# Encoder layer on 8 cores: weights and rows loaded in the opening, bands used five slots behind their scores, shared bank scheduled anew

## The diff under test

Three things, all in the order of work; no instruction of the computation is altered.

1. **Loads.** w1 (whole, 1.05 MB), w0, `wo` and the rows of sequences 2 and 3 are five DMAs issued by SP ahead of the first slot, behind the zero margins. w0 lands in the `ffn` buffers as before, w1 in the half of `prob`'s second buffer that nobody has written yet. The 26 issues within the slots go. POOL splits w1 first, two experts a slot in slots 0 to 3, then w0, one a slot in slots 4 to 11. ACT waits for the first 16 split steps before the exponentials of slot 8, which are the first to write that buffer.
2. **Bands.** LB goes from 4 to 5, and FFN_SLOT from 27 to 28. The contexts and all `POST` jobs, which count from LB, come one slot later; slot 27 has no expert half and its scores still go to the other bank pair; behind the last score slot there is one more slot with an expert half.
3. **Shared bank.** `PRE` and `FIRST` place the jobs anew, so that nearly every slot has at most one. Before, slots 16 and 32 had two (`STACK2` and `ROWS_T`); now `STACK2` and `STACK3` come in slots 15 and 16 and `ROWS_T` in slot 17, `VALUES` of a sequence shares slots 25 and 41 with `STACK0`, and the projection comes in slots 19 and 35 instead of 24 and 40.

```diff
-LT, LB = 1, 4
-
-PRE = {"SUMS": -42, "NORM": -36, "ROWS_T": -31, "PROJECT": -16, "HI": -13, "LO": -12, "STACK0": -10, "STACK1": -8,
-       "SPREAD0": -6, "SPREAD1": -4, "VALUES": -2, "STACK2": 0, "STACK3": 4, "SPREAD2": 6, "SPREAD3": 8}
-FIRST = {("SUMS", 1): 2, ("NORM", 1): 8, ("ROWS_T", 1): 14, ("VALUES", 0): 2}
+LT, LB = 1, 5
+
+PRE = {"SUMS": -38, "NORM": -34, "ROWS_T": -30, "PROJECT": -26, "HI": -24, "LO": -22, "STACK0": -14, "VALUES": -13,
+       "STACK1": -8, "SPREAD0": -6, "SPREAD1": -4, "STACK2": -2, "STACK3": 0, "SPREAD2": 8, "SPREAD3": 10}
+FIRST = {("SUMS", 1): 1, ("NORM", 1): 6, ("ROWS_T", 1): 14, ("PROJECT", 1): 16, ("HI", 1): 18, ("LO", 1): 20,
+         ("VALUES", 1): 19, ("STACK0", 1): 22, ("VALUES", 0): 2, ("STACK2", 0): 0, ("STACK3", 0): 4}
...
-FAR_T, FAR_P = 10, 12
-W_SLOT = (2, 10, 18)
-X_SLOT = (5, 9)
-
-FFN_SLOT = 27
+FAR_T, FAR_P = 6, 12
+W_SLOT = {1: (0, 2), 0: (4, 1)}
+
+FFN_SLOT = 28
...
-        stage = ffn[:, :, :].rearrange("p j t -> p (j t)")
         boot = prob[:, 1, :, :, :].rearrange("p n x k -> p (n x k)")
+        stage = (ffn[:, :, :].rearrange("p j t -> p (j t)"), boot[:, UH * S:UH * S + NE * HID])
...
+            for i, w in ((1, w1), (0, w0)):
+                sp.dma_start(stage[i].rearrange("p (n h) -> p n h", n=NE), w.rearrange("n e h -> e n h")).then_inc(s_stage[i], 16)
+            sp.dma_start(wo_sb[:, :, :, :], wo.rearrange("n (m p) e -> p n m e", p=P)).then_inc(s_wo_in, 16)
+            for b in range(2, NB):
+                sp.dma_start(resid[:, b, :, :], x_v[b]).then_inc(s_x[b], 16)
...
-                for i, w in enumerate((w0, w1)):
-                    e = slot - W_SLOT[i]
-                    if 0 <= e < NE:
-                        if i == 1:
-                            sp.wait_ge(s_part, 2 * (e + 1))
-                        sp.dma_start(stage[:, HID * e:HID * e + HID], w[e]).then_inc(s_stage[e], 16)
-                e = slot - W_SLOT[2]
-                if 0 <= e < NE:
-                    sp.dma_start(wo_sb[:, e, :, :], wo[e].rearrange("(m p) d -> p m d", p=P)).then_inc(s_wo_in, 16)
-                if slot in X_SLOT:
-                    b = 2 + X_SLOT.index(slot)
-                    sp.dma_start(resid[:, b, :, :], x_v[b]).then_inc(s_x[b], 16)
...
-                for i in range(2):
-                    e = slot - 2 - W_SLOT[i]
-                    if 0 <= e < NE:
-                        split_weights(i, e)
+                for i, (first, each) in W_SLOT.items():
+                    for e in range(each * (slot - first), each * (slot - first + 1)):
+                        if 0 <= e < NE:
+                            split_weights(i, e)
...
                 if slot == UH:
+                    act.wait_ge(s_part, 2 * NE)
                     act.wait_ge(s_e[1], 8)
```

More of the change, by code:

```diff
@@ L208, in layer_program @@
         s_id, s_small, s_wqkv, s_sel, s_ekw = (sem(n) for n in ("s_id", "s_small", "s_wqkv", "s_sel", "s_ekw"))
-        s_stage = [sem(f"s_stage{e}") for e in range(NE)]
+        s_stage = [sem(f"s_stage{i}") for i in range(2)]
         s_part, s_wo_in = sem("s_part"), sem("s_wo_in")
@@ L384, in split_weights @@
             def split_weights(i, e):
-                k = NE * i + e
-                landed = stage[:, HID * e:HID * e + HID]
-                gp_.wait_ge(s_stage[e], 16 * (i + 1))
+                k = NE * (1 - i) + e
+                landed = stage[i][:, HID * e:HID * e + HID]
+                gp_.wait_ge(s_stage[i], 16)
                 gp_.tensor_copy(w01_hi[:, i, e, :], landed).then_inc(s_part, 1)
@@ L611, in output @@
                 if j == 0:
-                    pe.wait_ge(s_wo_in, 16 * NE)
+                    pe.wait_ge(s_wo_in, 16)
                 else:
```

## What the kernel has to compute

```python
x = x + attention(layernorm(x))          # 16 heads of 8 features
#   idx  = clip(k - q, -64, 64) + 64
#   score = q . k / sqrt(8) + q . rel_emb_k[idx] / sqrt(8);  attn = softmax(score)
#   ctx  = attn @ v + sum_k attn[q, k] * rel_emb_v[idx]
#   then ctx @ W_out + b_out;  q, k, v = x @ W_qkv + b_qkv
x = x + experts(layernorm(x))            # 8 experts, hidden 256
#   top 2 of 8 gate logits, softmax over the two -> weights (0 for the others)
#   output = sum_e weights[e] * ((silu(x @ w0[e]) * (x @ w1[e])) @ wo[e])
```

## The kernel as it stood

| | us |
|---|---|
| median of 3 runs | 287.15 |
| lowest, highest | 284.46, 287.81 |
| profiled execution | 284.18 |
| span of its slowest core (7) | 282.3 |
| spans of cores 0 to 6 | 279.0, 275.7, 277.7, 275.2, 277.5, 274.0, 279.0 |

### One profiled run, no edit

How to read it: one execution, slowest core, us unless ns; L and a number is a source line. 1 busy time by engine, 2 the same in 40 slices (tenths; PEclk the granted TensorE clock), 3 DMA queues, 4 the chain that set the end, 5 groups by cost and what they waited for, 6 DMA issues and landing times.

```text
span 282.3 us, 8920 instructions; the slowest of 8 cores (274.0 to 282.3 us)
## 1 busy us (share of the span) xinstructions
PE 249.6 (88%) x3470; PEld 212.0 (75%) x3470; DVE 174.4 (62%) x422; ACT 143.6 (51%) x321; POOL 89.2 (32%) x159
## 2 busy tenths in 40 slices
PE   6668677979977689999999999999999999989894
PEld 2446466757756577988989898989888878879893
DVE  3977635474754744835666777457567563388884
ACT  1426445445644525666565766675756664223120
POOL 3616465599932005633131045332220120010000
PEclk9968979799999957999999999999999999999999
DMA  6302576765556451332324142523243433000000
GB/s 122 103 14 56 134 154 142 159 140 124 127 122 146 90 138 38 86 87 61 97 64 93 50 100 65 113 61 94 68 85 74 103 81 81 2 0 3 19 2 19
DMA packets 44345, 23.40 MB, mean 83 GB/s; under 512 B 8848, under 2 KB 44048, under 8 KB 44304
## 3 DMA queue, kind: packets, MB, share of 16 engines
q1 hardware_dynamic: 44304, 22.84, 35.2%
HBM read 13.19 MB, written 9.63 MB: 81 GB/s over the span
## 4 chain that ended last, share of the span: by engine, by line
PE 67%; DMA 13%; DVE 8%; SPq 5%; issue 3%; ACT 2%; POOL 0%; DVEq 0%; ACTq 0%; POOLq 0%
PE o_b L617 10%; PE pt_b L539 7%; DMA pscr<-prob 7%; PE s_b L527 6%; PE h_b L603 5%; DMA prel<-pscr 5%; PE rt_b L576 5%; SPq L302 4%; PE s_b L518 4%; PE rt_b L552 4%; PE h_b L605 4%; PE h_b L604 4%; PE lx_b L470 2%; PE rt_b L579 2%; DVE nmax L965 2%
## 5 line engine op out<-in xcount | busy, mean ns | idle before, releaser
L965 DVE TENSOR_REDUCE nmax<-s_b 128x2 f32<-128x512 f32 x51 | 35.2, 690 | 49.2 <-PE s_b L527 49.0
L812 ACT ACTIVATE prob<-s_b,nmax 128x256 f32<-128x256 f32 x102 | 42.8, 472 | 35.7 <-DVE nmax L965 35.6
L380 POOL TENSOR_TENSOR pm<-pT,tri 128x256 f32<-128x256 f32 x32 | 23.4, 732 | 100.5 <-ACT pT L820 83.5
L820 ACT ACTIVATE pT<-pt_b 128x512 f32<-128x512 f32 x64 | 38.3, 599 | 22.0 <-PE pt_b L539 20.4
L366 POOL TENSOR_TENSOR a<-qk,head 128x256 fp32r<-128x256 f32 x56 | 32.7, 615 | 29.9 <-ACT qk L753 29.9
L539 PE MATMUL pt_b<-small_sb,prob 128*128 128x128 f32 x256 | 40.8, 284 | 0.0
L552 PE MATMUL rt_b<-small_sb,prel 128*128 128x128 f32 x128 | 26.1, 287 | 13.9 <-DMA prel<-pscr 13.9
L617 PE MATMUL o_b<-wo_sb,ffn 128*128 128x128 f32 x256 | 34.2, 276 | 3.5 <-DVE resid L1057 3.4
L617 PEld LDWEIGHTS o_b<-wo_sb,ffn 128*128 128x128 f32 x256 | 31.3, 191 | 4.5 <-DVE ffn L1046 3.7
L539 PEld LDWEIGHTS pt_b<-small_sb,prob 128*128 128x128 f32 x256 | 32.0, 148 | 0.2
L603 PE MATMUL h_b<-xw_hi,w_hi 128*128 128x256 f32 x100 | 32.1, 321 | 0.0
(11 more groups left out here) (155 smaller groups left out, 483.3 us busy)
## 6 DMA issues: line engine op xcount, KB each, us to landing
prel<-pscr SPq DMA_DIRECT2D x128, 64.0 KB, 2.3
pscr<-prob SPq DMA_DIRECT2D x32, 160.0 KB, 2.2
pscr<-prob SPq DMA_DIRECT2D x16, 128.0 KB, 1.9
ffn<-w SPq DMA_DIRECT2D x16, 128.0 KB, 3.1
pscr<-prob SPq DMA_DIRECT2D x16, 96.0 KB, 2.0
wo_sb<-wo SPq DMA_DIRECT2D x8, 128.0 KB, 3.3
resid<-x SPq DMA_DIRECT2D x4, 128.0 KB, 3.7
out<-resid SPq DMA_DIRECT2D x4, 128.0 KB, 2.0
```

The source lines that it names most:

```text
L812: f(prob[:, u % 2, n, g2, :], logits(slot)[:, g2, 0:S], ACT.Exp, bias=nmax[:, slot % 2, g2:g2 + 1], scale=1.0).then_inc(s_exp, 1)
L820: f(pT[:, hu % 2, hp, :, :, :, :].rearrange("p x c h q -> p (x c) h q"), PT[:, :].rearrange("p (a q h) -> p a h q", a=NG * NC, h=GH), ACT. ...
L965: V.tensor_reduce(nmax[:, slot % 2, :], logits(slot)[:, :, 0:S], AX.X, ALU.max, negate=True).then_inc(s_mx, 1)
```

## Forecast, written ahead of the run

The first 100 us were taken as bound by the probabilities' DRAM trip, the rest by PE. An ordinary core's terms gave 267.7, plus 2.5 for the slowest core, 1.9 and 1 of allowances: 273 us, range 265 to 281.

## On the chip

The kernel now needs 3.6% less time.

The changed kernel has a median of 272.98 us (four runs, 272.51 to 273.37), beside 285.8 us of the kernel before (four runs, three of them those of the table above): ratio 0.9637, 95% interval 0.956 to 0.9714, so 3.6% faster. The other two of the kernel before have a mean of 283.2, and 273.0 is 0.964 of it; the 4.9% that was forecast was counted from a base 4 us too high. A later repetition (`e14_after_again`) gave 272.05 us and 0.9611 [0.952, 0.9702]. The profiled execution took 272.51 us, for a span of 270.7 us on core 2; the eight spans are 268.0 to 270.7.

What follows compares the result with a forecast made beforehand.

Steps and rivals of the forecast that it cites:

- slack arithmetic: Band data against PE's need, slots 3 to 27: 1.5 us short per pair at LB 4, 1.0 spare at LB 5.
- Bank schedule: PE's waits for the shared bank: moved jobs may remove some or add others; 0, between -2 and +2 us.
- Slots 3 to 27: Stretch without experts: 62.5 us on an ordinary core, 2.6 per slot; bounds 50 and 77.
- The clock credit: PE in slots 3 to 27: with less waiting, half of the missing 7% of 60 busy us returns, 2 us.
- The opening flood: Loads moved to the opening: 3.4 MB queued until 19 to 25 us, issue free; charge 0.7 us, bounds 0 and 3.
- flood: Rival: opening loads at 140 GB/s end at 34, first bands come at about 40; 282 us, no change; chance 0.07.
- The split on POOL: w1 split done by 38.3 us, 1 us before slot 8's exponentials; charge nothing, bounds 0 and 3.
- Landings near 2.2 in the first stretch: Sign in the next profile: pscr stores land in near 2.2 us; without weight traffic, 2.0 instead of 3.0.
- Slowest core: Whole span: an ordinary core takes 267.7 us, the slowest is allowed 2.5 more, giving 270.2.
- More than the wait: Rival: slots bound also by DVE and ACT order, settling at 2.9 us each; 280 us; chance 0.15.
- PE's floor: Rival: waits gone and full clock, 2.35 us per slot; 265 us; chance 0.16.
- SP's serial turn: Rival: store, landing, four loads and next store on SP become the bound, slower; 299 us; chance 0.04.

Runs made afterwards that it cites:

- e14_after_again: The changed kernel itself, unaltered, measured once more beside other runs on the same chip: 272.05 us, ratio 0.961 to the kernel before.
- e1_bands_alone: The kernel before with only LB 4 to 5 and FFN_SLOT 27 to 28, loads and bank schedule old: 294.87 us, ratio 1.040.
- e2_loads_alone: The changed kernel with LB = 4, FFN_SLOT = 27 and the old bank schedule, so only the loads are new: 280.96 us, ratio 0.991.

## Review

### Why the prediction was right or wrong, point by point

- **What bounds the first stretch (right).** The trip of the probabilities did. As a mean over the cores its waits went from 9.4 to 3.6 us, 2.3 in the repetition. The slack arithmetic (short by 1.5 us per pair at LB 4, 1.0 to spare at LB 5) named the right part and had its size too high. Its check against the trace, 18 us beside 16.3, rests on a miscount: the 16.3 of the earlier trace rows takes in the weight loads of line 552 and so has the first of the waits twice, once for a weight load (2.4 us) and once for the matmul behind it. PE itself waited 13.9 us on core 7, in 7 of 12 pairs, and 9.4 as a mean. Core 7 before, 25 to 103 us:

```profile
PE rt_b L552 <- DMA prel<-pscr: 13.9, 7, 2.8
```

- **The step that failed: "Bank schedule", "0, between -2 and +2".** Its working looked at the waits of the trace before and asked whether moved jobs would add or remove some. It did not ask what the old schedule would do under the new LB, nor the new under the old. Measured: without its bank schedule the change ends at 293.3 and with it at 273.0 us; this part, on which I put nothing, is worth 20 us beside LB = 5, and minus 15 beside LB = 4. The sum came out well because both parts change together; by the same arithmetic `e1_bands_alone` was expected at 275 to 278 us and took 294.9. That the forecast time held is in this part luck.
- **Slots 3 to 27 (a size was off).** The sum had 62.5 for an ordinary core and 0.7 for the opening; measured 66.4 (65.0 to 68.9 on the eight cores), in the repetition 65.0. Two terms were mis-sized. The late landings, 1.5 put back, and the 0.7 for the opening are together 2.2; measured 3.6 and 2.3 us of waits. And the stretch without any wait for `prel` was taken as 61.0; taking the waits off the means gives 66.4 - 3.6 = 62.8 and 65.0 - 2.3 = 62.7, 1.8 above. With LB = 6, less 0.2 and the mean of 2.3 for the build, it is 62.9. The prediction had two values, core 7's 77.1 - 16.3 = 60.8 and core 5's 64.2, or 62.2 with the clock's 2 taken off; its 61.0 lies by the former, which was the wrong one to go by. PE's own waits of 13.9 leave 63.2 on core 7, and the eight cores before give 73.8 - 9.4 = 64.4. From 64.4, less the clock's 2 and plus 2.2 of waits, the sum would have been 64.6.
- **The clock credit (right in size).** 2 us were expected back of PE's 60 busy. As means over the cores, PE's busy time in slots 3 to 27 fell from 60.5 to 59.1 us, in the repetition to 57.9: 1.4 and 2.6 came back, with the granted clock at 0.96 and 0.98 instead of 0.93. The forecast asked for 0.96 or more; five cores had it, three had 0.94 or 0.95. By the table it came with the loads and the bands together: with the bands and the bank's schedule alone the clock stayed at 0.93. Windows of core 0, and one of core 1, show that a wait can be followed by the lower level and need not be:

```profile
30.00:38.00 8.00, 5.48 (x82) 4.26 (x81) 5.46 (x9) 5.12 (x12) 7.62 (x14) 0.97 0.60 133
...
38.00:47.00 9.00, 8.40 (x117) 6.85 (x118) 3.44 (x7) 3.39 (x7) 8.60 (x16) 0.65 0.44 78
...
47.00:56.00 9.00, 8.84 (x156) 6.88 (x159) 5.49 (x10) 5.77 (x13) 5.36 (x10) 1.00 0.43 104
...
38.00:47.00 9.00, 7.98 (x150) 6.69 (x151) 4.75 (x10) 3.99 (x8) 8.60 (x16) 1.00 0.44 83
```

  PE on core 0 idled for 2.5 of the 8 us to 38, most of it in the one wait of 2.35 us for the first late band. For the next 9 us the clock was 0.65. Core 1 idled for 2.7 of the same 8 us, in a wait of 2.68 us, and its clock stayed at 1.00 (last row). The waits on the two cores:

```profile
38.01 0.66 PE L547 MATMUL rt_b<-small_sb,prel 128*128 128x128 f32 x2 [2.35 <-DMA prel<-pscr]
...
38.25 0.41 PE L547 MATMUL rt_b<-small_sb,prel 128*128 128x128 f32 x2 [2.68 <-DMA prel<-pscr]
```

  The lower clock cost core 0 some 2 us: from the maximum of slot 8 to that of slot 9 it took 4.2 us where core 1 took 2.3. The slot after it takes 4.2 to 4.5 on every core, whatever the clock. What decides whether the clock falls behind such a wait is open.

  The Trainium skill (TensorE: Matmul & The Clock Gate, Part 1) says that sustained activity releases the throttled clock. The trace agrees in direction only. By that rule alone all 7% of PE's time would have come back, some 4 us; 1.4 and 2.6 did. And on core 2 PE was busy for 9.00 of 9.00 us from 18 to 27 us while the clock stayed at 0.50 (first row of the windows above).
- **The opening flood (price 0.7, right in size; "their issue costs nothing" only by luck).** w1 landed in 9.8 us on core 0 and 11.1 on core 2, w0 in 12.9 and 13.5; 19 to 25 us was the forecast for the end. SP's timeline on core 0:

```profile
6.45 0.47 SPq L288 DMA_DIRECT2D prob<-w  x1
...
6.96 2.64 SPq L288 DMA_DIRECT2D ffn<-w  x1
...
9.82 1.65 SPq L289 DMA_DIRECT2D wo_sb<-wo  x1
...
11.51 8.66 SPq L291 DMA_DIRECT2D resid<-x  x2
...
21.08 6.38 SPq L299 DMA_DIRECT2D pscr<-prob  x3
...
27.57 2.03 SPq L309 DMA_DIRECT2D prel<-pscr  x4
```

  The rows of x for two sequences, 0.26 MB, held SP until 20.2 us: their two issues took 8.7 us, 8.1 of it the first (line 291 below). Store 0 was issued at 21.08, so 0.9 us were to spare, where the forecast had SP idle until then. Their issues and landings, line 291 on core 0:

```profile
L291 SPq DMA_DIRECT2D resid<-x x2: 471/4308/8144, 11.5 to 19.7; - x2
...
DMA to landing us min/median/max: 4.0/7.9/11.8
```

  So they were in at about 23.5 us (11.5 + 11.8, 19.7 + 4.0). The loads of the first pair were issued at 27.57 on this core and from 25.4 on the others (26.18 before, on core 7). The first wait on core 0 came in slot 7, not in slot 5. The rival "flood" (first bands about 40, no change) did not come. The Trainium skill (DMA: Bandwidth & Descriptors, Queues, rings and completion order) says that each engine takes an issuer's descriptors in ring order; the trace agrees: store 0, issued at 21.08, landed 2.9 us later, at 24.0, just behind the rows of x and within the 20 to 26 of the prediction. It cost little, as the next store landed in 1.8 us again.
- **The split on POOL (right).** Its last step, and the exponentials of slot 8 on ACT (core 0):

```profile
37.63 0.73 POOL L385 TENSOR_TENSOR w_lo<-prob,w_hi 128x256 fp32r<-128x256 f32 x1
...
41.23 0.84 ACT L808 ACTIVATE prob<-s_b,nmax 128x256 f32<-128x256 f32 x2 [1.07 <-POOL w_hi L383]
```

  The split ends at 38.4 us, forecast 38.3. The second row puts ACT's 1.07 us of idle time down to a split step of POOL, but the last of them had ended 2.9 us earlier: the scores of slot 8 were late after the wait in slot 7, and the cover was 2.9 us instead of 1.
- **Landings near 2.2 in the first stretch (missed).** `e2_loads_alone` had 2.0 to 2.2 on seven cores. In the profiled execution after, core 0 has 2.6 and the eight cores 2.2 to 3.3, beside 2.4 to 3.3 before; and from 105 to 215 us it ranges from 1.9 to 3.2 by the core, though all run the same program. Store landings, core 0 (27 to 90 us), core 0 and core 2 (105 to 215 us):

```profile
pscr<-prob SPq DMA_DIRECT2D x12, 160.0 KB, 2.6
...
pscr<-prob SPq DMA_DIRECT2D x16, 160.0 KB, 1.9
...
pscr<-prob SPq DMA_DIRECT2D x16, 160.0 KB, 3.2
```

  The 1 us of slack that the prediction counted on here did not come, and this may be a good part of the waits that came out over 1.5 us. What sets the landing is open.
- **Slot 27 to 28, 28 to 63, the tail.** Forecast 2.6, 123 and +1.7; measured 2.0, 122.2 and +1.4 (51.1 to 52.5). Right within 1 us each, and each on the good side.
- **Slowest core.** Forecast: an ordinary core 267.7, the slowest 2.5 over it, span 270.2. Measured: median 269.9, the slowest 0.8 over it, span 270.7. Two errors of 2 us with opposite signs: the slots were costlier, and in this execution the cores lay close together. That closeness is luck: in the other three runs of the changed kernel the slowest core stood 1.6 to 2.2 us over the median, in the profiled one of the repetition 2.9, so the allowance of 2.5 was sound. The allowances of 1.9 and 1.0 us were 1.8 (272.51 - 270.7) and 0.5 (272.98 - 272.51).
- **The rivals.** "More than the wait" (2.9 a slot, 280): measured 2.7 to 2.8 a slot, about halfway from 2.6, with DMA waits in them; it came in part. "PE's floor" (2.35 a slot): no. "SP's serial turn": no; SP and the data kept pace.

### What to carry to other kernels

When a hand-written schedule shares one bank between jobs, list for every job which constant its slot counts from. A step that shifts one constant moves one set of jobs through the other, and each collision costs more than the copy it waits for (here about 2.2 us for a copy of 0.60), as the engine that empties the bank has its own order. Such a shift and its new schedule are one edit: list the jobs of each slot before and after, and price the two together. And take the length of a stretch without its waits from all cores, not from the slowest, with the waits of PE's matmuls alone.

### What the runs showed that was not expected

- A DMA issue can hold its engine: with 3.1 MB ahead of them in its queue two small issues took 8.66 us of SP, where one in the slots took about 0.43.
- One wait of 2.35 us of PE was followed by 9 us at a granted clock of 0.65, with PE busy for 8.4 of them; a wait of 2.68 us on the next core, in the same stretch, by 9 us at 1.00.
- Stores of 160 KB landed in 1.9 us on one core and 3.2 us on another core, in the same execution and stretch.
- A filler of 12 products kept PE at 1.00 instead of 0.50 from 18 to 27 us on core 2 and was worth nothing measurable: most of its lead of 1.2 to 2.0 us at slot 3 was gone by slot 8, with a new wait of 1.6 us for the shared bank between them.
